# Attention on projected values instead of a projection of the context, in a fused adaLN, attention and mixture-of-experts kernel

## The diff under test

For each batch TensorE now makes the projected values `v = h Wv^T ga` from `ht` (with `1 + ca` and `sa` already in it) and `wvt_ga` (`values`); VectorE evicts them over `n_sb` (`value_evict`). The context multiplies the transposed probabilities, now the stationary operand in 128-column tiles, with these values, so that its product is the attention's output in token order: `project_out`, ScalarE's `c_evict`, `wvg`, the value rows and GpSimd's `add_vrow` go. The context alternates between two PSUM banks, `ht` has two buffers, and the residual comes two iterations after its scores instead of three. The second norms of batches 0 and 1, the router and the weights of batch 0 are placed about one iteration earlier; `weight_rows(0)`, `router(1)`, `w_transposes(0)` and `router_exp(1)` now stand inside the attention loop. The diff, without declarations of buffers and semaphores:

```diff
--- before.py
+++ after.py
@@ -44,16 +44,15 @@
     U = B * HB
     KW = 64 + E
     WHOLE = 96
-    H2_LATE = ((B - 2, 1), (B - 1, 26))
-    LOGITS_LATE = ((B - 2, 14), (B - 1, 33))
+    H2_LATE = ((B - 2, 0), (B - 1, 26))
+    LOGITS_LATE = ((B - 2, 12), (B - 1, 33))
+    VALUES_AT = (1, 3, 5, 6)
     NORM2_LAST = 20
     H2_LO_LATE = ((B - 2, 19), (B - 1, 35))
     AHEAD = 4
     ROUTE_STEPS = 18
-    ROUTE_ATTENTION = (7, 6)
-    ROUTE_PASSAGE = 6
     ROUTE_AT = 3
-    WT_AT = (12, 12)
+    WT_AT = (10, 12)
 
     with ExitStack() as ctx:
...
@@ -379,12 +371,6 @@
                 rsqrt_var(1, b, var_eps2_ready, rstd2_ready)
                 normalise(1, b, x1_sb, (n2_transposed,), b, n2_sb[:], n2_ready)
 
-            def add_vrow(b):
-
-                pool.wait_ge(vrow_ready, 1)
-                pool.wait_ge(n_ready, b + 1)
-                pool.tensor_tensor(x_sb[:, b], x_sb[:, b], vrow[:, b:b + 1].to_broadcast([P, T, D]), ALU.add).then_inc(vrow_added, 1)
-
             def router_exp(b):
                 pool.wait_ge(logits_less_max_ready, b + 1)
                 pool.tensor_tensor(ex[:, b], euler[:], le[:, b], ALU.pow).then_inc(router_exp_ready, 1)
@@ -407,26 +393,15 @@
 
             for u in range(U):
                 b, first = u // HB, u % HB == 0
-                if first and b:
-                    add_vrow(b - 1)
-                if u == U - 2:
-                    h2_split_lo(0)
-                    norm2(1)
-                if u == U - 1:
-                    add_vrow(B - 1)
                 if not first and b + 2 < B:
                     norm1(b + 2)
-                if u == 1:
-
-                    pool.wait_ge(wvt_ga_ready, 1)
-                    pool.wait_ge(cols1_ready, 1)
-                    pool.tensor_tensor(wvg[:], wvt_ga[:], ca1[:, :, None].to_broadcast([P, B, D]), ALU.mult).then_inc(wvg_ready, 1)
-                if u == U - 3:
-                    norm2(0)
+                if u in (U - 4, U - 2):
+                    norm2((u - U + 4) // HB)
+                if u in (U - 3, U - 1):
+                    h2_split_lo((u - U + 3) // HB)
                 if u >= 3:
                     for e in range(NE * (u - 3) // (U - 3), NE * (u - 2) // (U - 3)):
                         weights_lo(e)
-            h2_split_lo(1)
             for b in range(2, B):
                 rsqrt_var(1, b, var_eps2_ready, rstd2_ready)
             for b in range(2, B):
@@ -443,15 +418,16 @@
                 act.wait_ge(n_transposed, b + 1)
                 if b == 0:
                     act.wait_ge(cols1_ready, 1)
-                else:
-                    act.wait_ge(ht_lo_ready, b)
-                    act.wait_ge(ht_hi_ready, b)
-                act.activation(ht, a_ps[:], ACT.Identity, scale=ca1[:, b:b + 1], bias=cols[:, SA, b:b + 1]).then_inc(ht_ready, 1)
+                if b >= 2:
+                    act.wait_ge(values_mm, b - 1)
+                    act.wait_ge(ht_lo_ready, b - 1)
+                    act.wait_ge(ht_hi_ready, b - 1)
+                act.activation(ht[:, b % 2], a_ps[:], ACT.Identity, scale=ca1[:, b:b + 1], bias=cols[:, SA, b:b + 1]).then_inc(ht_ready, 1)
                 act.wait_ge(ht_ready, b + 1)
                 if b >= 2:
                     act.wait_ge(scores_ready, T * (b - 1))
                     act.wait_ge(ht_lo_ready, b - 1)
-                act.activation(ht_hi[:, b % 2], ht, ACT.Copy).then_inc(ht_hi_ready, 1)
+                act.activation(ht_hi[:, b % 2], ht[:, b % 2], ACT.Copy).then_inc(ht_hi_ready, 1)
 
             def q_split_hi(b):
                 if b >= 2:
@@ -477,12 +453,6 @@
                 act.activation(pt_sb[:, u % 2, :, i * P:(i + 1) * P], t_ps[n % 2][:].rearrange("p (k q) -> p k q", k=T),
                                ACT.Copy).then_inc(pt_ready, 1)
 
-            def c_evict(u):
-                act.wait_ge(context_ready, u + 1)
-                if u:
-                    act.wait_ge(attention_ready, u)
-                act.activation(ct[:], c_ps[:, 0:HT * P], ACT.Copy).then_inc(ct_ready, 1)
-
             def h2_make(b):
 
                 act.wait_ge(n2_transposed, b + 1)
...
@@ -504,6 +474,12 @@
             def router_exp(b):
                 act.wait_ge(logits_less_max_ready, b + 1)
                 act.activation(ex[:, b], le[:, b], ACT.Exp).then_inc(router_exp_ready, 1)
+
+            def weight_rows(b):
+                act.wait_ge(wst_transposed, b + 1)
+                if b >= 2:
+                    act.wait_ge(wt_stored, 16 * (b - 1))
+                act.activation(wt_rows[WHOLE:, b % 2], a_ps[WHOLE:WHOLE + E, :], ACT.Copy).then_inc(wt_rows_ready, 1)
 
             ht_make(0)
             q_split_hi(0)
@@ -519,18 +495,15 @@
                         q_split_hi(b + 1)
                     if u < U:
                         exps(HT * u + i)
-                    if i == 0 and u == U - 2:
-                        router_exp(0)
-                if u >= 2:
-                    c_evict(u - 2)
-                if u in (U - 3, U - 1):
-                    h2_make((u - U + 3) // HB)
+                    if i == HT - 1 and u in (U - 3, U - 1):
+                        router_exp((u - U + 3) // HB)
+                if u in (U - 4, U - 2):
+                    h2_make((u - U + 4) // HB)
+                if u == U - 1:
+                    weight_rows(0)
                 if u == 0:
                     act.wait_ge(wv_ga_transposed, 1)
                     act.activation(wvt_ga[:], o_ps[:].rearrange("p (b d) -> p b d", b=B), ACT.Copy).then_inc(wvt_ga_ready, 1)
-                if u == 1:
-                    act.wait_ge(vrow_mm, 1)
-                    act.activation(vrow[:], c_ps[:].rearrange("p (b d) -> p b d", b=B), ACT.Copy).then_inc(vrow_ready, 1)
                 if 2 <= u < U:
                     for e in range(NE * (u - 2) // (U - 2), NE * (u - 1) // (U - 2)):
                         weights_hi(e)
@@ -558,12 +531,6 @@
                 src = act_sb if k < HC else t_sb
                 act.activation(t_hi[:, K % SL], src[:, K % SL], ACT.Copy).then_inc(t_hi_ready, 1)
 
-            def weight_rows(b):
-                act.wait_ge(wst_transposed, b + 1)
-                if b >= 2:
-                    act.wait_ge(wt_stored, 16 * (b - 1))
-                act.activation(wt_rows[WHOLE:, b % 2], a_ps[WHOLE:WHOLE + E, :], ACT.Copy).then_inc(wt_rows_ready, 1)
-
             def y_evac(b, cs=slice(0, S)):
 
                 act.wait_ge(accumulated, (b + 1) * NK)
...
@@ -634,6 +598,11 @@
                 if b >= 2:
                     dve.wait_ge(scores_ready, T * (b - 1))
                 dve.tensor_tensor(q_lo[:, b % 2, cs], ps, full(q_hi[:, b % 2, cs]), ALU.subtract).then_inc(q_lo_ready, 1)
+
+            def value_evict(b):
+
+                dve.wait_ge(values_mm, b + 1)
+                dve.tensor_copy(v_sb[:, b].rearrange("p t d -> p (t d)"), a_ps[:]).then_inc(values_ready, 1)
 
             def row_max(n):
                 dve.wait_ge(scores_ready, n + 1)
@@ -648,10 +617,9 @@
 
                 b, t0 = u // HB, HT * (u % HB)
                 dve.wait_ge(rinv_ready, u + 1)
-                dve.wait_ge(attention_ready, u + 1)
-                dve.wait_ge(vrow_added, b + 1)
+                dve.wait_ge(context_ready, u + 1)
                 for t in range(t0, t0 + HT):
-                    i = dve.scalar_tensor_tensor(x1_sb[:, b, t], o_ps[:, (t - t0) * D:(t - t0 + 1) * D], rinv[:, b, t:t + 1],
+                    i = dve.scalar_tensor_tensor(x1_sb[:, b, t], x_ps[u % 2][:, (t - t0) * D:(t - t0 + 1) * D], rinv[:, b, t:t + 1],
                                                  x_sb[:, b, t], ALU.mult, ALU.add)
                 i.then_inc(x1_ready, 1)
 
...
@@ -816,39 +783,43 @@
                 if u < U:
                     row_max(HT * u)
                     if u == U - 2:
-                        router_logits(0)
+                        route_on(5)
                     if u == U - 1:
-                        route_on(ROUTE_ATTENTION[1])
-                    if u >= 3:
-                        row_sums(u - 3)
+                        route_on(3)
+                        router_logits(1)
+                        route = router_steps(1)
+                    if u >= 2:
+                        row_sums(u - 2)
                     row_max(HT * u + 1)
                 else:
-                    row_sums(u - 3)
+                    weights_t(0)
+                    row_sums(u - 2)
                 if u:
                     if not first and b + 1 < B:
                         q_split_lo(b + 1)
                     if first and b < B - 1:
                         ht_split_lo(b + 1)
-                if u >= 3:
-                    residual(u - 3)
-                    stats2(u - 3)
+                    if u in VALUES_AT:
+                        value_evict(VALUES_AT.index(u))
+                if u == U - 3:
+                    router_logits(0)
+                    route_on(4)
+                if u == U - 2:
+                    route_on(3)
```

(105 more changed lines are left out.)

## The computation

```python
x = L0_attn_x                                   # (B, S, D) = (4, 512, 128), float32
mod = (_silu(L0_c) @ L0_wmod).reshape(4, 6, 1, -1)
sa, ca, ga, sb, cb, gb = (mod[:, i] for i in range(6))
ga = (2 * (ga >= 0) - 1) * jnp.maximum(jnp.abs(ga), 0.25)      # gb likewise
h = _layernorm(x) * (1 + ca) + sa
q = einsum('btd,od->bto', h, Wq); k = ... Wk; v = ... Wv
weights = softmax(einsum('bqd,bkd->bqk', q, k) / sqrt(D))
x = x + ga * einsum('bqk,bkd->bqd', weights, v)
h = _layernorm(x) * (1 + cb) + sb
# per token: top 2 of 8 experts by softmax(h @ router_w + router_b), weighted by that probability,
# plus one shared expert; each is gelu(h @ w1 + b1) @ w2 + b2 with D = 128, H = 256
x = x + gb * ffn(h)
```

## Where the time went without the edit

| | |
|---|---|
| time, median of 3 runs | 174.95 us (174.9 to 174.95) |
| the profiled execution: its time / span in the trace | 174.82 us / 172.8 us |
| TensorE (PE) busy | 160.5 us, 93% |
| VectorE (DVE) busy | 143.9 us, 83% |
| ScalarE (ACT) busy | 135.6 us, 78% |
| GpSimd (POOL) busy | 54.4 us, 31% |
| granted TensorE clock, mean | 0.997 of full speed |
| the chain that ended last | PE 79%, POOL 8%, DVE 7%, ACT 2% |

### One profiled run, no edit

The page is one execution under the profiler, slowest core; times in us unless marked ns, Lnnn a source line. Parts: engine busy times, 40 slices in busy tenths (PEclk is TensorE's granted clock), DMA queues, the critical chain, the costliest instruction groups (busy, mean ns, idle before and its releaser), DMA issues.

```text
span 172.8 us, 2942 instructions
## 1 busy us (share of the span) xinstructions
PE 160.5 (93%) x781; PEld 131.3 (76%) x781; DVE 143.9 (83%) x395; ACT 135.6 (78%) x255; POOL 54.4 (31%) x62
## 2 busy tenths in 40 slices
PE   0599999999999987999999999999999999999992
PEld 0587888888889755888878877888888888888860
DVE  2799777765897699999589998998899987989971
ACT  2147997997969929998869679989878899978852
POOL 3246597774999611000096000019100000000000
PEclk9999999999999999999999999999999999999998
DMA  5980000000000491000194010059110048110001
GB/s 189 397 347 2 0 4 0 2 0 4 0 2 0 119 298 73 4 0 2 36 303 156 0 61 0 3 171 272 51 61 0 0 124 312 57 61 2 0 0 61
DMA packets 6751, 13.71 MB, mean 79 GB/s; under 512 B 920, under 2 KB 1328, under 8 KB 6480
## 3 DMA queue, kind: packets, MB, share of 16 engines
q1 hardware_dynamic: 6736, 13.54, 22.8%
HBM read 12.42 MB, written 1.11 MB: 78 GB/s over the span
## 4 chain that ended last, share of the span: by engine, by line
PE 79%; POOL 8%; DVE 7%; ACT 2%; DMA 1%; issue 1%; DVEq 0%; POOLq 0%
PE bank L929 22%; PE bank L931 21%; PE bank L930 21%; PE bank L983 4%; PE bank L970 3%; POOL rstd L361 2%; PE bank L940 2%; POOL w_lo L398 2%; POOL w_lo L399 2%; DMA x_sb<-x 1%; PE bank L1019 1%; PE bank L994 1%; DVE stats L600 1%; DVE x_sb L654 1%; PE bank L1035 1%
## 5 line engine op out<-in xcount | busy, mean ns | idle before, releaser
L547 ACT ACTIVATE p_sb<-bank,late_sb 128x512 f32<-128x512 f32 x72 | 49.0, 683 | 4.3 <-PE bank L931 3.8
L559 ACT ACTIVATE t_hi<-pt_sb 128x512 fp32r<-128x512 f32 x64 | 40.3, 630 | 11.1 <-DVE pt_sb L865 10.4
L873 DVE TENSOR_TENSOR t_lo<-pt_sb,t_hi 128x512 fp32r<-128x512 f32 x64 | 43.8, 684 | 1.4 <-ACT t_hi L559 1.1
L929 PE MATMUL bank<-t_hi,w_hi 128*128 128x512 f32 x72 | 29.5, 410 | 1.5 <-DVE t_lo L873 1.3
L929 PE MATMUL bank<-h_hi,w_hi 128*128 128x512 f32 x72 | 29.1, 404 | 0.0
L931 PE MATMUL bank<-h_hi,w_lo 128*128 128x512 f32 x72 | 28.5, 395 | 0.0
L931 PE MATMUL bank<-t_hi,w_lo 128*128 128x512 f32 x72 | 28.4, 395 | 0.0
L930 PE MATMUL bank<-t_lo,w_hi 128*128 128x512 f32 x72 | 28.4, 395 | 0.0
L930 PE MATMUL bank<-h_lo,w_hi 128*128 128x512 f32 x72 | 28.4, 395 | 0.0
L390 POOL TENSOR_TENSOR ex<-euler,le 128x32 f32<-128x32 f32 x2 | 12.8, 6380 | 43.4 <-DVE le L687 43.4
L865 DVE TENSOR_TENSOR pt_sb<-p_sb,wb_even 128x512 f32<-128x512 f32 x32 | 21.9, 683 | 1.7 <-ACT p_sb L547 1.7
(11 more groups left out here) (129 smaller groups left out, 269.9 us busy)
## 6 DMA issues: line engine op xcount, KB each, us to landing
wb_even<-wt_dram SPq DMA_DIRECT2D x16, 256.0 KB, 5.3
w_sb<-wt_dram SPq DMA_DIRECT2D x16, 256.0 KB, 5.6
w_sb<-w SPq DMA_DIRECT2D x2, 1152.0 KB, 7.7
x_sb<-x SPq DMA_DIRECT2D x4, 256.0 KB, 4.0
out<-x_sb SPq DMA_DIRECT2D x3, 256.0 KB, 2.0
early_sb<-early SPq DMA_DIRECT2D x1, 386.0 KB, 3.3
out<-x_sb SPq DMA_DIRECT2D x2, 128.0 KB, 1.7
late_sb<-late SPq DMA_DIRECT2D x1, 205.5 KB, 3.4
```

The costliest lines, as they stand in the source:

```text
L547: act.activation(act_sb[:, K % SL], hid_ps[K % AHEAD][:], ACT.Gelu, bias=b1[:, k // HC, k % HC:k % HC + 1]).then_inc(gelu_ready, 1)
L559: act.activation(t_hi[:, K % SL], src[:, K % SL], ACT.Copy).then_inc(t_hi_ready, 1)
L873: dve.tensor_tensor(t_lo[:, K % SL], src[:, K % SL], full(t_hi[:, K % SL]), ALU.subtract).then_inc(t_lo_ready, 1)
L929: pe.matmul(ps, lhs[0], rhs[0], start=start, stop=False)
```

## Measured

The edit cost 2.8% of the run time.

The kernel after the change took 179.81 us (median of 4 runs, 179.07 to 179.98) against 174.93 us before (median of 4, 174.71 to 174.95): slower, ratio 1.0275, 95% interval 1.0256 to 1.0295. The profiled execution took 179.92 us with a span of 177.9 us, 5.1 us more than before.

What follows compares the result with a forecast made beforehand. The prediction took TensorE to bound the attention but not the passage, where VectorE works off a queue. Its sum was 174.95 - 0.9 - 2.8 + 2.0 = 173.25 us; likeliest 173.2 us, range 171.4 to 174.9.

Steps and rivals of the forecast that it cites:

- TensorE bounds the attention, and not the passage: From 34 to 44 us TensorE is busy for all 10.00 us; from 55 to 66 us only 9.33 of 11.
- TensorE's work falls by 0.9 us, and so does the time: Projections (3.7 us) and value rows (0.89) go, new values (3.6) come, context columns stay the same: net 0.9 us less.
- The shorter passage takes away 2.8 us of TensorE's waiting: Passage: weights, router and one residual done earlier remove 1.7 us of idle time and about 1.1 us hidden in records.
- TensorE waits about 1 us for each of two norms, 2.0 us in all: Second norms of batches 0 and 1: 4.6 to 4.9 us from the context's end, within one iteration, give 2.0 us back.
- The clock stays at full speed: TensorE's clock: the prediction does not mention it and its sum has no term for it.
- The strongest way to a slower kernel: Evictions and router steps before VectorE's row maxima, with both norms, stall TensorE 4.5 us: 175.7 us; slower overall: chance 0.14.

## Review

### Why the kernel got slower, and where the prediction went wrong

**The main cause.** The change made TensorE, which bounds the attention, wait for results that the other engines deliver too late: its waits before the first hidden product of the experts rose from about 0.9 us to 6.3 us, and a fall to the lower clock behind them cost another 1.1 to 1.6 us. Undoing things one after another gives the shares of the 4.9 us (179.81 against 174.93):

| put back | time | difference |
|---|---|---|
| nothing | 179.81 us | |
| the norms, the router and the weights of batch 0 one iteration later, as before | 177.53 us | 2.3 us |
| also the eviction of the values ahead of the second row maximum | 176.58 us | 0.95 us |
| also the residual three iterations after its scores | 176.69 us | none |
| what is left: the projected values in place of the projection | | about 1.8 us over the kernel before |

So the largest single part, 2.3 us, is the early placement, and it contains the low clock: with idle TensorE filled by matmuls that nobody reads, the clock stayed at 1.00 and the kernel took 178.71 us, 1.1 us less. 0.95 us is where the eviction stands (1.4 us when it alone was moved, where the clock also stayed at 1.00 in two of four executions), and the last 1.8 us is the exchange of projection for values itself. The shares hold for this order of undoing. No kernel with a PSUM bank of their own for the values was run, so how much of the eviction's share is the shared bank is not shown.

**The prediction, step by step.**

*TensorE bounds the attention, and not the passage.* Right for the kernel before and for the experiments: with the placements of before and one eviction, making the values of one batch instead of four took 3.2 us off the time (175.98 to 172.79 us), 1.06 us for each group of 0.89 us.

*TensorE's work falls by 0.9 us, and so does the time.* Wrong as a term of the time. (The forecast's own numbers, 3.7 + 0.89 - 3.6, give 1.0 us.) The four groups of values (3.6 us) all stand ahead of the last scores. Of what goes, the value rows (0.89 us) and six of the eight projections (2.7 us) stood in the attention, so that its work did not fall at all; the context, as sixteen records in 1.80 us instead of eight in 1.73, adds about 0.07 us each, so that TensorE's work fell by only about 0.3 us in all. The two projections that stood in the passage, the stretch from the first hidden product to the second accumulation (0.9 us), were worth nothing there with the placements of before: it took 10.2 us without and 10.3 us with them, since the norm on GpSimd, the residual and the splits on VectorE set its length. With every placement as before, the exchange cost about 1.8 us instead of saving 0.9. How these 1.8 us divide is shown only in part: leaving out the three later evictions gave 0.7 us; by the trace another 0.7 us is TensorE's wait ahead of the fifth score, since the low split of q stands behind the first eviction, and about 0.5 us the longer context, seven of which stand ahead of the first hidden product. No run takes away either of these two alone.

*The shorter passage takes away 2.8 us of TensorE's waiting.* Right in kind, but about double the size. The passage went from 10.3 to 7.9 us, 2.4 us, of which 0.9 us are the two projections that the forecast had already counted. From start to start, TensorE's waits in it fell from 2.2 to 0.8 us, 1.4 us; there were never 2.8 us of them. Another 0.4 us came by the last accumulation.

*TensorE waits about 1 us for each of two norms, 2.0 us in all.* This is the step that failed: these 2.0 us stood for all that TensorE would wait. For the norms themselves they were about right: that of batch 0 came 1.2 us late, that of batch 1 about 0.4 us. (That the norm set the start of TensorE's transposes already in the kernel before was a misreading: it ended at 49.91 us, they started at 50.09, 1.73 us behind the start of the context, which is the context's own pace.) But there were five waits, 6.3 us in all. The sum counted only the chain from context to norm and put the other waits at nothing. It left out what an engine in program order does to the rest: the bank `a_ps` now serves the transposes, the values and the second norm's transposes, and the transposes wait until VectorE has evicted the values (1.8 us for batch 2; 0.8 us at the norm of batch 1, where the norm alone would have left about 0.4); the router of batch 0 was issued in the iteration in which VectorE still had to read q out of the same bank `q_ps` (1.2 us); and the router of batch 1 waited for the eighteen small steps of batch 0 on VectorE, which keep their intermediate results in that same bank and whose end came later by the row maxima and residuals in between (1.3 us). The Trainium skill (PSUM — Partial Sum Buffer, section "PSUM bank collisions raise a hardware error") says to guard PSUM with semaphores by bank and quadrant of partitions, or more simply by bank, and not by address. The trace agrees in so far as this program does so: the router of batch 1 writes other columns of the bank than the steps of batch 0 use, and it started at 54.69 us, after the last of these steps had begun at 54.36 us and taken 0.18 us.

*The clock stays at full speed.* Assumed without saying so, and wrong in all four executions of the kernel after the change (0.985 to 0.990 over the span, against 0.997 before). From 50 to 55 us TensorE was busy for 3.31 us of 5; from 56.6 to 59.6 us it was then granted 0.50 of its clock, 1.2 GHz, and three groups of matmuls that take 2.68 us at full clock took 4.31. The Trainium skill (TensorE: Matmul & The Clock Gate, section "What's actually happening") says that a gate halves the array's clock according to how busy it has lately been; by that rule the trace agrees, as the fall came behind the idle time and went away when the waits were filled.

*The strongest way to a slower kernel*, stalls of 4.5 us and a time of 175.7 us, was the one that happened, through the very work it named, evictions and router steps on VectorE; it was undersized by 1.8 us of waits, and had neither the clock nor the oversized savings in it. By the traces the change comes to 5.4 us more waits and 1.6 us of clock ahead of the first hidden product, less 0.3 us of work, 1.4 us of waits in the passage and 0.4 us behind it: 4.9 of the 5.1 us by which the span grew.

### What to carry to other kernels

Where an engine is full, count what leaves and what enters it separately for each stretch: work that is moved from a stretch that another engine bounds into one that this engine bounds costs its full length, and the total says nothing of it. Before placing a chain an iteration earlier, list every wait of the instruction that is moved, its PSUM bank's last reader too, and ask in which place of that reader's program the read stands; the late result is often not the one that the move is about. And a row of waits of about 1 us on TensorE can cost more than its sum, through the clock (here 1.1 to 1.6 us on top of 6.3).

### What was not expected of the hardware

The fall of the clock was not the same in each execution of the same kernel: with the eviction moved forward two executions had 1.00 over the span and took 177.31 and 178.09 us, two had 0.985 or 0.986 and took 178.78 and 178.65 us. TensorE had been idle for 1.0 us of two in 36 to 38 us and in 42 to 44 us as well, and there the clock stayed at 1.00 in the profiled execution of the kernel after the change. And with the late residual and the early eviction, TensorE took 5.4 us in the profiled execution (14.5 to 19.9 us) for what took it 4.5 us (14.4 to 18.9) with the early residual. Its fp32r matmuls there started 0.43 us apart until 15.8 us, where in the other kernel they were 0.32 and 0.23 us apart from 14.8 us on, though the granted clock shows as 1.00 in both. With the matmuls in the waits, an early residual and the late eviction, they were 0.43 us apart until 15.9 us too, so the residual is not the cause. The runs with the late residual and the early eviction spread over 1.4 us, and the reason stays open.
